# Routed experts run on gathered tokens, in 16 tiles of 128 rows, instead of on all tokens

## The edit

The router's top two experts of a token give it two places in a DRAM table of rows: the expert's section, and its rank among the tokens that chose that expert, counted by matmuls with a triangle of ones. Tokens, turned so that a token is a row, are written to their places with their number and weight by 12 indirect DMAs of GpSimd (96 rows each); the table is first filled with rows that point to a spare row of the output. Sixteen tiles of 128 rows, as many as any routing can need, are then run: the expert of a tile is read into a register, and its weights, all eight of which now stay in SBUF, are addressed by it. A tile is loaded, transposed, taken through gate, up, silu and product (rows on partitions), transposed, taken through down, weighted, and added to the output in DRAM by an indirect DMA with addition. The shared expert and the residual are written to the output ahead of that.

```diff
+TILE = 128
+TILES = (TOP * TOK + EXP * (TILE - 1)) // TILE
+PER_EXPERT = -(-TOK // TILE)
+XROWS = (EXP * PER_EXPERT + TILES - EXP) * TILE
+ROW = EMB + 2
+ROW_SLOTS = 5
+WSLOT = 2 * (GU + DOWN)
...
+POOL_LOW = (0, 1, 4, 5, 7, 9)
+VEC_LOW = tuple(j for j in range(BLOCKS) if j not in POOL_LOW)
...
+            sp.wait_ge(S["pad_ready"], 1)
+            sp.dma_start(xd.rearrange("(b p) f -> p b f", p=TILE),
+                         pad[:, :].unsqueeze(1).to_broadcast([TILE, XROWS // TILE, ROW])).then_inc(S["prefilled"], 16)
+            sp.dma_start(out[TOK:TOK + TILE, :], pad[:, 0:EMB]).then_inc(S["prefilled"], 16)
...
+            def load_rows(t):
+                if t >= ROW_SLOTS:
+                    sp.wait_ge(S["y_out"], 16 * (t - ROW_SLOTS + 1))
+                b = sp.value_load(table[1:2, t:t + 1], min_val=0, max_val=XROWS // TILE - 1)
+                sp.dma_start(xrow[:, t % ROW_SLOTS, :], xd[bass.ds(b * TILE, TILE), :])\
+                  .then_inc(row_in[t % ROW_SLOTS], 16)
+            sp.wait_ge(S["x_out"], 16 * TOP * GROUPS)
+            sp.wait_ge(S["prefilled"], 32)
+            sp.wait_ge(S["routed"], DONE["table", 1])
+            for t in range(2):
+                load_rows(t)
+            sp.wait_ge(S["down_mm"], 1)
+            load_weights(SHARED + 4)
+            load_weights(SHARED + 5)
+            for t in range(2, ROW_SLOTS):
+                load_rows(t)
+            sp.wait_ge(S["acc_done"], GROUPS)
+            sp.dma_start(out[0:TOK, :].rearrange("(g p) f -> p g f", p=RT), acc[:, :, :]).then_inc(S["out_first"], 16)
+            sp.wait_ge(S["down_mm"], SHARED_DOWNS)
+            sp.wait_ge(S["h_lo"], UPS)
+            sp.wait_ge(S["w_hi"], 2 * (SHARED + 3))
+            load_weights(SHARED + 6)
+            load_weights(SHARED + 7)
+            for t in range(ROW_SLOTS, TILES):
+                load_rows(t)
...
+            def split_weights(j):
+                for part in range(2):
+                    lo, hi, raw = weight_part(j, part)
+                    pool.wait_ge(S["w_hi"], 2 * j + part + 1)
+                    pool.tensor_tensor(lo, raw, hi.bitcast(F32), ALU.subtract).then_inc(S["w_lo_pool"], 1)
+            split_weights(0)
+            split_weights(1)
...
+            def dispatch(t, n):
+                k, c = n // RC, n % RC
+                if n == 0:
+                    pool.wait_ge(S["prefilled"], 32)
+                    pool.wait_ge(S["ids_ready"], HALVES)
+                    pool.wait_ge(S["row_act"], t + 1)
+                    pool.wait_ge(S["row_dve"], t + 1)
+                    pool.wait_ge(S["routed"], DONE["weights", t])
+                    pool.wait_ge(S["routed"], DONE["places", t])
+                pool.indirect_dma_start(xd, bass.IndirectOffsetOnAxis(place[:, t, k, c:c + 1], 0), tok_rows[t][:, k, c, :],
+                                        None).then_inc(S["x_out"], 16)
+            dispatch_after = {5: (0,), 6: (1, 2), 7: (3,), 8: (4,), 9: (5,)}
+            for n in range(UPS):
                 e, t, m = moe_step(n)
-                rows = MCH[m][1]
+                r = MCH[m][1]
                 pool.wait_ge(S["h_hi"], n + 1)
-                pool.tensor_tensor(hlo[0:rows, e % 2, m, half(t)], prod[0:rows, n % 2, :],
-                                   hhi[0:rows, e % 2, m, half(t)].bitcast(F32), ALU.subtract).then_inc(S["h_lo"], 1)
-            for n in range(STEPS * SHARED, STEPS * BLOCKS):
-                e, t, m = moe_step(n)
-                rows = MCH[m][1]
-                if n % STEPS == 0:
-                    pool.wait_ge(gate_in[e - SHARED], 16)
-                pool.wait_ge(S["silu"], n + 1)
-                pool.wait_ge(S["h_mul"], n - 1)
-                pool.tensor_tensor(sil[0:rows, 1, n % 2, :], sil[0:rows, 0, n % 2, :],
-                                   gate[0:rows, e - SHARED, half(t)], ALU.mult).then_inc(S["gated"], 1)
+                pool.tensor_tensor(hid[e][1][0:r, m, half(t)], prod[0:r, n % 4, :],
+                                   hid[e][0][0:r, m, half(t)].bitcast(F32), ALU.subtract).then_inc(S["h_lo"], 1)
+                for i in dispatch_after.get(n, ()):
+                    dispatch(0, i)
+            for i in range(TOP * RC):
+                dispatch(1, i)
+            split_weights(4)
+            split_weights(5)
+            for t in range(TILES):
+                if t == 0:
+                    split_weights(7)
+                    pool.wait_ge(S["out_first"], 16)
+                if t == 2:
+                    split_weights(9)
+                pool.wait_ge(S["t_y"], t + 1)
+                if t >= 1:
+                    pool.wait_ge(S["y_out"], 16 * t)
+                pool.indirect_dma_start(out, bass.IndirectOffsetOnAxis(xrow[:, t % ROW_SLOTS, EMB:EMB + 1].bitcast(U32), 0),
+                                        yrow[:, t % 2, :], None, compute_op=ALU.add).then_inc(S["y_out"], 16)
+            pool.wait_ge(S["y_out"], 16 * TILES)
...
+            def x_high(t):
+                act.wait_ge(S["x_t"], t + 1)
+                if t >= 2:
+                    act.wait_ge(S["gu_mm"], gate_up(UPS + t - 2, 1))
+                act.activation(xT_hi[:, t % 2, :, :], ps[:, 5, 0:EMB].rearrange("p (c n) -> p c n", c=CH), ACT.Copy)\
+                   .then_inc(S["xt_hi"], 1)
+            def tile_silu(t):
+                act.wait_ge(S["gu_mm"], gate_up(UPS + t, 0))
+                if t >= 2:
+                    act.wait_ge(S["h_mul"], UPS + t - 1)
+                act.activation(sil_t[:, t % 2, :], ps[:, 2 * (t % 2), 0:MOE_I], ACT.Silu).then_inc(S["silu"], 1)
+            def h_high(t):
+                act.wait_ge(S["t_t"], t + 1)
+                if t >= 2:
+                    act.wait_ge(S["down_mm"], SHARED_DOWNS + t - 1)
+                act.activation(hT_hi[:, t % 2, :, :], ps[:, 4, 0:MC * TILE].rearrange("p (c n) -> p c n", c=MC), ACT.Copy)\
+                   .then_inc(S["h_hi"], 1)
+            def weigh(t):
+                act.wait_ge(S["down_mm"], SHARED_DOWNS + t + 1)
+                if t >= 2:
+                    act.wait_ge(S["y_out"], 16 * (t - 1))
+                act.activation(yrow[:, t % 2, :], ps[:, 6 + t % 2, 0:EMB], ACT.Copy,
+                               scale=xrow[:, t % ROW_SLOTS, EMB + 1:EMB + 2]).then_inc(S["t_y"], 1)
+            x_high(0)
+            split_after = {0: (6,), 2: (7,), 3: (8,), 5: (9,)}
+            for t in range(TILES + 2):
+                if t + 1 < TILES:
+                    x_high(t + 1)
+                if t < TILES:
+                    tile_silu(t)
+                if 1 <= t <= TILES:
+                    h_high(t - 1)
+                if t >= 2:
+                    weigh(t - 2)
+                for j in split_after.get(t, ()):
+                    split_weights(j, 0)
+                    split_weights(j, 1)
...
+            def x_low(t):
+                dve.wait_ge(S["xt_hi"], t + 1)
+                if t >= 2:
+                    dve.wait_ge(S["gu_mm"], gate_up(UPS + t - 2, 1))
+                dve.tensor_tensor(xT_lo[:, t % 2, :, :], ps[:, 5, 0:EMB].rearrange("p (c n) -> p c n", c=CH),
+                                  xT_hi[:, t % 2, :, :].bitcast(F32), ALU.subtract).then_inc(S["xt_lo"], 1)
+            def tile_product(t):
+                dve.wait_ge(S["silu"], UPS + t + 1)
+                dve.wait_ge(S["gu_mm"], gate_up(UPS + t, 1))
+                if t >= 2:
+                    dve.wait_ge(S["t_t"], t - 1)
+                dve.tensor_tensor(hp[:, t % 2, :], sil_t[:, t % 2, :], ps[:, 1 + 2 * (t % 2), 0:MOE_I], ALU.mult)\
+                   .then_inc(S["h_mul"], 1)
+            def h_low(t):
+                dve.wait_ge(S["h_hi"], UPS + t + 1)
+                if t >= 2:
+                    dve.wait_ge(S["down_mm"], SHARED_DOWNS + t - 1)
+                dve.tensor_tensor(hT_lo[:, t % 2, :, :], ps[:, 4, 0:MC * TILE].rearrange("p (c n) -> p c n", c=MC),
+                                  hT_hi[:, t % 2, :, :].bitcast(F32), ALU.subtract).then_inc(S["t_lo"], 1)
+            x_low(0)
+            split_after = {1: 6, 4: 8}
+            for t in range(TILES + 1):
+                if t + 1 < TILES:
+                    x_low(t + 1)
+                if t < TILES:
+                    tile_product(t)
+                if t >= 1:
+                    h_low(t - 1)
+                if t in split_after:
+                    split_weights(split_after[t])
...
+            def turn(src, t, b):
+                for c in range(RC):
+                    for k in range(CH):
+                        o = EMB * c + 128 * k
+                        last = pe.transpose(ps[0:RT, b + o // 512, o % 512:o % 512 + 128], src[:, k, group(RC * t + c)],
+                                            ident)
+                return last
...
+            def turn_tokens(t):
+                if t == 1:
+                    pe.wait_ge(S["acc_copied"], 1)
+                turn(xn, t, 5).then_inc(S["x_turned"], 1)
+            def turn_residual(t):
```

(239 more changed lines are left out.)

503 lines of the change are left out of this document (247 added, 256 removed).

## The program it belongs to

```python
logits = x_flat @ gate_w.T                                  # 8 experts
scores = jax.nn.softmax(logits, axis=-1)
_, topk_ids = jax.lax.top_k(scores, 2)
in_topk = jax.nn.one_hot(topk_ids, E, dtype=x.dtype).sum(axis=1)
w = scores * in_topk
g, u = (gu[..., :I], gu[..., I:])                           # gu = x_flat times experts_gate_up, I = 352
h = jax.nn.silu(g) * u
expert_out = jnp.einsum('nei,ehi->neh', h, experts_down)
out = jnp.einsum('neh,ne->nh', expert_out, w)
shared = jax.nn.silu(x_flat @ shared_gate_w.T) * (x_flat @ shared_up_w.T) @ shared_down_w.T
out = out + jax.nn.sigmoid(x_flat @ shared_expert_gate_w.T) * shared
```

## The kernel as it stood

| | before |
|---|---|
| time, median of 3 runs (lowest, highest) | 393.8 us (388.91, 394.28) |
| span of the profiled execution | 387.5 us |
| TensorE matmul busy | 341.4 us, 88% |
| VectorE, ScalarE, GpSimd busy | 232.5, 179.4, 128.9 us |
| chain that ended last | PE 61%, DVE 17%, issue 9%, ACT 8% |
| DMA traffic | 30.72 MB |

### Profiler output for the unedited kernel

One profiled execution on the slowest core, in us unless ns is written; L12 is line 12 of the kernel. 1 busy time (PEld: TensorE's weight loads), 2 busy tenths in 40 slices (PEclk: granted clock), 3 DMA queues, 4 the chain that ended last, 5 costly groups with the idle time before them and its releaser, 6 DMA issues.

```text
span 387.5 us, 7033 instructions
## 1 busy us (share of the span) xinstructions
PE 341.4 (88%) x2670; PEld 278.8 (72%) x2670; DVE 232.5 (60%) x484; ACT 179.4 (46%) x353; POOL 128.9 (33%) x129
## 2 busy tenths in 40 slices
PE   5979797498999757897799997799899999999996
PEld 3869475234446435565599985799799999999996
DVE  2669895755622498989668525626834645646541
ACT  4367353459556303432363745734443633634530
POOL 5495473400000980325000014322342532523540
PEclk9999999689999969969999999999999999999999
DMA  8994008000003300030200000065303113020001
GB/s 269 440 431 184 3 8 343 7 0 2 1 2 112 115 0 0 0 108 21 99 0 2 1 3 0 2 194 195 110 4 112 65 49 113 14 99 3 0 2 61
DMA packets 9394, 30.72 MB, mean 79 GB/s; under 512 B 1385, under 2 KB 3281, under 8 KB 8850
## 3 DMA queue, kind: packets, MB, share of 16 engines
q1 hardware_dynamic: 9058, 30.07, 21.0%
q0 software_dynamic: 304, 0.22, 0.2%
HBM read 29.67 MB, written 0.61 MB: 78 GB/s over the span
## 4 chain that ended last, share of the span: by engine, by line
PE 61%; DVE 17%; issue 9%; ACT 8%; POOL 2%; DMA 1%; DVEq 1%; ACTq 0%; SPq 0%; POOLq 0%
PE ps L1332 12%; PE ps L1334 11%; PE ps L1333 11%; PE ps L1526 3%; PE ps L1326 3%; PE ps L1497 3%; PE ps L1312 3%; PE ps L1318 2%; DVE hlo L1262 2%; DVE kx L873 2%; PE ps L1416 2%; PE ps L1405 1%; DVE prod L1291 1%; POOL sil L513 1%; DVE hg L1079 1%
## 5 line engine op out<-in xcount | busy, mean ns | idle before, releaser
L1332 PE MATMUL ps<-xhi,guhi 128*128 128x288 f32 (+1 forms) x240 | 72.2, 301 | 3.9 <-DVE prod L1291 3.7
L1333 PE MATMUL ps<-xhi,gulo 128*128 128x288 f32 (+1 forms) x240 | 70.7, 295 | 0.0
L1334 PE MATMUL ps<-xlo,guhi 128*128 128x288 f32 (+1 forms) x240 | 70.6, 294 | 0.0
L513 POOL TENSOR_TENSOR sil<-sil,gate 128x288 f32<-128x288 f32 (+1 forms) x48 | 45.1, 940 | 69.5 <-ACT sil L775 67.7
L1291 DVE TENSOR_TENSOR prod<-sil,ps 128x288 f32<-128x288 f32 (+1 forms) x60 | 26.9, 450 | 65.0 <-POOL sil L513 51.5
L775 ACT ACTIVATE sil<-ps 128x288 f32<-128x288 f32 (+1 forms) x60 | 24.5, 409 | 65.4 <-PE ps L1334 65.4
L1332 PEld LDWEIGHTS ps<-xhi,guhi 128*128 128x128 f32 (+1 forms) x240 | 42.9, 179 | 7.3 <-DVE prod L1291 5.2
L1333 PEld LDWEIGHTS ps<-xhi,gulo 128*128 128x128 f32 (+1 forms) x240 | 42.9, 179 | 0.1
L1334 PEld LDWEIGHTS ps<-xlo,guhi 128*128 128x128 f32 (+1 forms) x240 | 42.9, 179 | 0.0
L1332 PE MATMUL ps<-hhi,dnhi 128*128 128x288 f32 (+1 forms) x120 | 36.0, 300 | 1.9 <-DVE hlo L1262 1.9
L1333 PE MATMUL ps<-hhi,dnlo 128*128 128x288 f32 (+1 forms) x120 | 35.4, 295 | 0.0
(11 more groups left out here) (234 smaller groups left out, 774.4 us busy)
## 6 DMA issues: line engine op xcount, KB each, us to landing
guraw<-moe_gu SPq DMA_DIRECT2D x10, 704.0 KB, 4.1
w1a<-w1x SPq DMA_DIRECT2D x1, 4096.0 KB, 15.9
w2a<-w2x SPq DMA_DIRECT2D x1, 4096.0 KB, 26.6
gate<-gate_dram SPq DMA_DIRECT2D x9, 288.0 KB, 6.8
dnraw<-moe_down SPq DMA_DIRECT2D x10, 256.0 KB, 4.3
fw<-ffn_w SPq DMA_DIRECT2D x2, 1024.0 KB, 10.1
X<-patches SPq DMA_DIRECT2D x6, 288.0 KB, 4.5
dnraw<-moe_down SPq DMA_DIRECT2D x10, 96.0 KB, 4.8
```

Source lines behind the costliest of these rows:

```text
L513: pool.tensor_tensor(sil[0:rows, 1, n % 2, :], sil[0:rows, 0, n % 2, :], gate[0:rows, e - SHARED, half(t)], ALU.mult).then_inc(S["gated"], 1)
L1332: pe.matmul(bank, whi, xh, start=first, stop=False)
L1333: pe.matmul(bank, wlo, xh, start=False, stop=False)
L1334: return pe.matmul(bank, whi, xl, start=False, stop=final)
```

## Measured

The kernel now needs 6.3% more time.

The changed kernel took 417.38 us (median of 4 runs, 412.69 to 418.92) where the kernel before took 391.81 us beside it: 1.0627 times as long, 95% interval 1.0563 to 1.0691. The profiled execution of the changed kernel lasted 418.92 us, with a span of 417.1 us.

A forecast was written before the change was run, and what follows sets the result against it. GpSimd's serial scatters were to bound the kernel: scatter 0 near 294 us, scatter 2 near 311, 14 scatters of 4.5 us ending near 374, with the distance of time from span 378 us; 8 times in 10 between 352 and 408.

The forecast's parts named there:

- 14 scatters of 4.5 us end near 374 us: Routed tiles' return on GpSimd: from scatter 2 near 311 us, scatters issued one after another's landing end near 374 us.
- The price of a scatter: GpSimd's scatter with addition for each tile: 4.5 us, taken from small transfers of 3.6 to 5.0 us to landing.
- The strongest way to the other side: Scatter adding 128 rows in DRAM takes 7 us, not 4.5; chain ends near 411 us, time 416 us.
- The 4 us that the prediction added from the span to the time: End of the kernel: usual distance of time from span, taking 374 us to 378 us.
- The weight splits: GpSimd ahead of first and third scatter: two splits of an expert's 2176 columns, 6.8 us each, delaying those scatters.
- TensorE's gain: Routed stage: 16 tiles of about 4.3 us, 69 us in all, gain 50 us; TensorE alone ends near 350 us.
- The late start: Ahead of the tiles: shared experts' transposes, ranks, down products cost 13 to 15 us; first tile near 273 us, not 257.

## Looking back

### Why the prediction was wrong

The prediction was 378 us, a gain, in a range of 352 to 408 us; the kernel took 417.4 us, 6.3% longer than the one before, which took 391.8 us.

**The main cause of the measured outcome** is a loop over the five row slots, the buffers into which the tiles' rows are loaded. A scatter, the DMA that adds a finished tile to the output, reads its row numbers from the tile's slot; only once it has landed is a later tile loaded into that slot. TensorE, in program order, takes the transposes of that load ahead of the down product of the tile two scatters on. Scatter, row load, transposes, gate and up, down, weighing and the next scatter thus stand in one chain of 13.6 us, for two tiles. With a slot for every tile, and only what that needs changed, the kernel took 388.9 us, 28.5 us less, and 0.990 of the kernel before (0.985 to 0.996): without the loop the loss is gone. The number of slots sets the number of tiles in a round. With two weight splits moved from GpSimd to VectorE in each of the following, four slots gave one tile in 13.7 us and 486.3 us in all, five gave two and 402.3 us, and six came to the time of 16 (376.8 and 377.7 us).

**The step that failed** is "14 scatters of 4.5 us end near 374 us". It took the scatters for the slowest of several streams that overlap, and laid their own pace end to end. The row load's wait for the scatter five tiles back, in plain sight in the diff, was not followed through TensorE's order of work to the next scatter. The sum put 75.5 us between the start of the first scatter (294 us) and that of the last (311 and 13 times 4.5, so 369.5). With a slot for every tile that stretch took 75.1 us, so the sum fits a kernel without the loop; in the changed kernel it took 103.5 us. Of these, 81.1 us lay between the third scatter and the last, 6.2 us each. The 22.4 us from the first to the third, where the forecast had 17, were 16.5 us with a slot for every tile: there too the load of tile 5 waited for the first scatter, TensorE for that load (9.6 us idle), and ScalarE, behind it, gave out the second weight split late. Most of the rest of the miss is the first scatter, which left at 306.5 us and not 294, 9 us of it with the first tile (below).

**The price of a scatter was right.** The prediction took 4.5 us a scatter from GpSimd's small transfers (3.6 to 5.0 us to landing). Scatters took 3.7 us to landing, and where nothing else held them they followed one another every 4.5 us, the other 0.7 us passing between a landing and the start of GpSimd's next scatter. The Trainium skill, page "DMA: Bandwidth & Descriptors", section "Anatomy of one DMA — SWDGE (gpsimd) path", gives about 2.0 us plus the bytes at 436 GB/s for a DMA from GpSimd; an estimate from that for 128 KB is 2.3 us. The trace has 3.7 us, of which GpSimd's own part is 1.54 us, and the trace decides. The strongest way to the other side that the prediction named, a scatter of 7 us, was to end at 411 us (its own terms, 311 and 14 times 7, give 409) and take 416 us. That this lies near the measured time is a coincidence: no scatter took 7 us, they waited. The 4 us that the prediction added from the span to the time were 1.8 us in the profiled execution.

**The weight splits were the right term, with the right sign.** GpSimd was to do two of them ahead of the first and third scatter, and did: at 301.4 and 323.8 us, each some 4.9 us, not 6.8. They were in the forecast, so they explain none of the miss, but they are the second cost of the change: with them moved to VectorE and nothing else changed the kernel took 402.3 us, 15.0 us less, still 1.030 of the kernel before (1.021 to 1.039).

**TensorE's gain was there, and could not be had.** The prediction had 4.3 us of TensorE for a tile (3.1 for the products, the rest for five transposes) and an end near 350 us if nothing else bound. With a slot for every tile, the splits moved and plain stores in place of the scatters, so that the experts' sum is left out, a tile took 3.5 us and the span ended at 355.7 us. The products took 3.1 us, as forecast; the 1.2 us for the transposes rested on no row, and in that run they held TensorE for about 0.4 us a tile. With the scatters kept the same kernel took 377.7 us: about 20 us go to scatters that wait for one another, which is the bound that stands next behind the loop.

**The late start was put a little low.** The first tile was to start near 273 us, not 257, with 13 to 15 us counted for transposes, ranks and smaller down products, an estimate that rested on no row. In the profiled execution its first transpose ran at 282.1 us; of the 9 us, 5 are a later start of the whole mixture of experts (first silu at 228.7 us, 223.5 before). Kernels with the same work up to there had their first silu between 222.6 and 228.7 us, so these 5 us are no cost of the change that the runs show. From first silu to first transpose it was 53.4 us in the changed kernel, and 51.8 to 53.7 us in all the variants; before, the first routed matmul (257.7 us) came 34.2 us after the first silu. So routing, dispatch and the shared products delay the routed stage by 17.6 to 19.5 us.

**The lower clock came with the loop, and was not its cause.** TensorE's mean granted clock in the stage was 0.71, in the rounds of the loop 0.75: a gate or up matmul of 352 columns took 0.29 us at the lower level, 1.2 GHz, after TensorE had stood idle for a row load, and 0.16 us at 2.4 GHz. With six slots, the same matmuls without those long waits, the clock was 1.00 from 300 to 355 us; with four, and longer waits, it was 0.62 from 300 to 460 us. Twelve gate and up matmuls stand in each round, so the lower clock lengthens it by about 12 times 0.13, or 1.6 of 13.6 us, and a little more for the transposes and down products: far too little to be the loop. The Trainium skill, page "TensorE: Matmul & The Clock Gate", section "Part 1: The HAM clock gate", calls the lower clock the default state, which activity releases; these stretches agree.

### What to carry to other kernels

A buffer is in use until its last reader is done, and where the last reader is a DMA that returns the result, the ring of buffers ties the end of one tile to the load of a later one. Write out that loop with every engine's program order (which tile's load stands ahead of which tile's result) and divide its length by the tiles that fit into one round; only then compare with the slowest single stream. Here a sixth slot, 1 KB more in each partition, was enough to bring the tiles to the pace of the scatters.

### What the runs showed of the hardware

- An indirect DMA with addition of 128 rows of 1 KB into DRAM landed 3.7 us after its issue, and one without addition, of 96 rows, after 2.4 us. Chained by their semaphore, those with addition followed one another every 4.5 us.
- One dispatch (an indirect DMA that writes tokens to their table) took GpSimd 5.46 us, the others 0.92 to 1.12, in the changed kernel's timeline of GpSimd:

```profile
265.99 5.46 POOL L622 DMA_INDIRECT xd<-rows,place  x1 [0.17 <-issue]
271.76 0.92 POOL L622 DMA_INDIRECT xd<-rows,place  x1 [0.30 <-issue]
```

It began just after VectorE had started four weight splits, from 265.78 us on, 4.88 us busy (its timeline):

```profile
265.78 4.88 DVE L1336 TENSOR_TENSOR wslot<-wraw,wslot 128x1408 fp32r<-128x1408 f32 x4
```

It ended 0.8 us after the last of them. The same dispatch took 5.46 or 5.47 us in all seven profiles with the dispatch. The Trainium skill, page "SBUF — State Buffer", section "SBUF: two separate sides", says that a VectorE operation with two SBUF inputs and a GpSimd operation that reads SBUF shut each other out for a whole instruction. The rows fit that. But this dispatch is in every run also the first of the second half of the tokens, and no run moved these splits, so the cause is not shown.
